# ScalarE's two table loads at other steps of the first pass, in an attention and feed-forward block

## The diff under test

The sine table's load moves from step (2, 12) to (2, 7) and no longer waits for the angles (it reads a column of the identity); the sine from (2, 14) to (2, 13); the square root's table load from (3, 3) to (3, 11). The last two pieces of the angles move on VectorE from (2, 7) and (2, 10) to (2, 9) and (2, 11). The steps in which one engine takes both late halves change with them in groups 2 and 3.

```diff
-FIRST_BOTH_LATE = ((1, 11, 13, 15), (3, 8, 10, 12, 14), (3, 5, 8, 10), (5, 8, 11, 13))
-DVE_BOTH_LATE = ((), (), (12,), (3,))
+FIRST_BOTH_LATE = ((1, 11, 13, 15), (3, 8, 10, 12, 14), (3, 5, 9, 11), (5, 8, 13))
+DVE_BOTH_LATE = ((), (), (7,), (11,))
...
                 def sine_table():
 
-                    act.wait_ge(angles_ready, 1)
-                    nc.scalar.activation(spare_act[:, :], angles[:, 0, 0:1], ACT.Sin)
+                    nc.scalar.activation(spare_act[:, :], ident[:, 0:1], ACT.Sin)
...
-                             ((3, 8), lambda: take_q(3)), ((2, 12), sine_table), ((2, 14), trig), ((3, 3), sqrt_table)])
+                             ((3, 8), lambda: take_q(3)), ((2, 7), sine_table), ((2, 13), trig), ((3, 11), sqrt_table)])
...
-                         + list(zip(((1, 10), (1, 12), (1, 14), (2, 3), (2, 5), (2, 7), (2, 10)),
+                         + list(zip(((1, 10), (1, 12), (1, 14), (2, 3), (2, 5), (2, 9), (2, 11)),
                                     trig_angles(trig))))
```

## What the kernel has to compute

```python
# x: (1, 2048, 128); D = 128, 16 heads of 8
def attn(x):                        # applied to layernorm(x)
    q, k, v = split((x @ w_qkv).reshape(1, 2048, 16, 24))
    w = relu(einsum('bhqd,bhkd->bhqk', q, k) / sqrt(8))
    w = w / (sum(w, axis=-1) + 1e-6)
    y = x + (einsum('bhqk,bhkd->bhqd', w, v) as (1, 2048, 128)) @ w_out + b_out
    return (y - mean(y)) * rsqrt(var(y) + 1e-5) * gamma + beta
def ffn(x):                         # applied to layernorm(x)
    real = x @ cos(theta + theta_noise)
    imag = x @ sin(phi + phi_noise)
    return sqrt(real * real + imag * imag)
x = x + attn(layernorm(x))
x = x + ffn(layernorm(x))
```

## Baseline

| | |
|---|---|
| time, median of 3 | 423.46 us (423.32 to 423.5) |
| profiled execution: its time, its span | 423.44 us, 421.6 us |
| busy: TensorE, VectorE, ScalarE | 412.7 us, 331.6 us, 338.6 us |
| TensorE's share of the chain that ended last | 94% |
| granted TensorE clock, mean | 0.998 |
| undisturbed step of the first pass, TensorE | scores 0.50 us, values 1.06 us, 1.43 us from start to start |
| the two table loads | 1.28 us each, at 88.31 and 98.71 us |
| projection of queries, row means on TensorE | 1.12 us at 80.69, 0.70 us at 112.34 |

### One profiled run, no edit

One profiled execution on the slowest core, in us unless ns is written; L12 is line 12 of the kernel. 1 busy time (PEld: TensorE's weight loads), 2 busy tenths in 40 slices (PEclk: granted clock), 3 DMA queues, 4 the chain that ended last, 5 costly groups with the idle time before them and its releaser, 6 DMA issues.

```text
span 421.6 us, 8980 instructions
## 1 busy us (share of the span) xinstructions
PE 412.7 (98%) x3270; PEld 120.5 (29%) x3270; DVE 331.6 (79%) x652; ACT 338.6 (80%) x594; POOL 48.3 (11%) x62
## 2 busy tenths in 40 slices
PE   8899999999999999999999999999999999999995
PEld 6323222222222322222222322222222322222234
DVE  6776778788688897777778898777788798777856
ACT  2867888888788788888888888788888898888864
POOL 4794000000001000000400000000100100000111
PEclk9999999999999999999999999999999999999999
DMA  5127841001021100101011100101012000000200
GB/s 168 26 51 144 162 106 62 6 13 38 2 60 49 51 2 20 34 0 51 26 51 57 26 27 8 44 2 52 26 50 58 2 26 0 26 2 27 68 2 25
DMA packets 11133, 17.40 MB, mean 41 GB/s; under 512 B 3092, under 2 KB 4756, under 8 KB 10708
## 3 DMA queue, kind: packets, MB, share of 16 engines
q1 hardware_dynamic: 10948, 16.70, 14.7%
q10 hardware_dynamic: 144, 0.13, 0.2%
HBM read 3.86 MB, written 5.10 MB: 21 GB/s over the span
## 4 chain that ended last, share of the span: by engine, by line
PE 94%; DVE 2%; ACT 1%; DMA 1%; POOL 0%; issue 0%; DVEq 0%
PE pv L1101 60%; PE sc L1066 27%; PE pv L1156 2%; PE pv L998 1%; PE pv L1007 1%; PE pv L1019 1%; DMA x_sb<-x_dram 1%; PE pv L1127 1%; PE pv L1108 0%; DVE stats L697 0%; PE sc L1156 0%; PE pv L987 0%; DVE x L923 0%; PE sc L1108 0%; DVE xn L709 0%
## 5 line engine op out<-in xcount | busy, mean ns | idle before, releaser
L1101 PE MATMUL pv<-w_buf,v_sb 128*32 128x512 f32 x2048 | 272.3, 604 | 0.0
L743 DVE TENSOR_SCALAR w_buf<-sc 128x512 f32<-128x512 f32 x256 | 177.0, 691 | 71.5 <-PE sc L1066 62.1
L576 ACT ACTIVATE w_buf<-sc 128x512 f32<-128x512 f32 x256 | 153.3, 599 | 65.4 <-PE sc L1066 64.7
L582 ACT ACTIVATE w_buf<-sc 128x512 f32<-128x512 f32 (+1 forms) x254 | 182.5, 719 | 0.0
L1066 PE MATMUL sc<-q_rep,k_rep 32*128 32x512 f32 x1024 | 133.1, 494 | 0.6 <-ACT w_buf L582 0.6
L748 DVE TENSOR_SCALAR w_buf<-sc 128x512 f32<-128x512 f32 x182 | 125.0, 687 | 0.0
L1066 PEld LDWEIGHTS sc<-q_rep,k_rep 32*128 32x128 f32 x1024 | 51.7, 181 | 214.6 <-ACT w_buf L576 176.5
L1101 PEld LDWEIGHTS pv<-w_buf,v_sb 128*32 128x32 f32 x2048 | 40.4, 108 | 66.6 <-ACT w_buf L582 35.4
L473 POOL TENSOR_TENSOR oT<-o_raw,o_scale 128x512 f32<-128x512 f32 (+1 forms) x4 | 5.1, 1281 | 159.7 <-DMA o_scale<-inverse_dram 99.3
L489 POOL TENSOR_TENSOR mag<-sq 128x256 f32<-128x256 f32 x6 | 4.4, 728 | 77.5 <-ACT sq L622 77.5
L479 POOL TENSOR_TENSOR x<-x,mv 128x512 f32<-128x512 f32 (+1 forms) x5 | 4.4, 871 | 68.4 <-DVE x L840 55.6
(11 more groups left out here) (124 smaller groups left out, 148.1 us busy)
## 6 DMA issues: line engine op xcount, KB each, us to landing
pv_dram<-pv_sb SPq DMA_DIRECT2D x15, 256.0 KB, 2.0
q_rep<-q_hi SPq DMA_DIRECT2D x30, 64.0 KB, 2.1
q_rep<-q_lo SPq DMA_DIRECT2D x30, 64.0 KB, 2.1
k_rep<-k_hi SPq DMA_DIRECT2D x6, 256.0 KB, 4.2
k_rep<-k_lo SPq DMA_DIRECT2D x6, 256.0 KB, 5.4
x_sb<-x_dram SPq DMA_DIRECT2D x3, 256.0 KB, 3.9
o_raw<-pv_dram SPq DMA_DIRECT2D x3, 256.0 KB
o_scale<-inverse_dram SPq DMA_DIRECT2D x3, 256.0 KB
```

Source lines behind the costliest of these rows:

```text
L576: nc.scalar.activation(w_buf[:, s % W_STEPS, 0, :], early[:, 0, :], ACT.Relu).then_inc(relu[0], 2 if none else 1)
L582: nc.scalar.activation(w_buf[:, s % W_STEPS, 2:2 + n, :], late[:, 0:n, :], ACT.Relu).then_inc(relu[0], 1)
L743: nc.vector.tensor_scalar(w_buf[:, s % W_STEPS, 1, :], early[:, 1, :], 0.0, None, ALU.max).then_inc(relu[1], 2 if both else 1)
L1101: last = nc.tensor.matmul(bank[32 * i:32 * i + 32, :], v_sb[:, k, HPG * g + i, :], w_buf[:, s % W_STEPS, i, :], start=(k == 0), stop=(k == ...
```

## A guess before measuring

TensorE was taken to set the pace, at 1.43 us a step in its first pass. The sum was 423.46 - 0.78 + 0.16 = 422.84 us; the forecast was 422.85 us, range 422.5 to 423.35.

## On the chip

Change in run time: -0.13%.

| | before | after |
|---|---|---|
| time, median of 22 runs each | 423.48 us (423.26 to 423.76) | 422.90 us (422.68 to 423.11) |
| profiled execution: its time, its span | 423.44 us, 421.6 us | 422.92 us, 421.1 us |
| busy: TensorE, VectorE, ScalarE | 412.7, 331.6, 338.6 us | 412.2, 332.3, 338.1 us |

The ratio is 0.9987, with a 95% interval of 0.9981 to 0.9993: 0.58 us less, within 0.2% of before and clear of noise. The granted clock was the same (0.998 and 0.999).

The account below looks back on a forecast made before the run.

Parts of the forecast that it names:

- Each load costs TensorE 0.39 us: At the two table loads before the change: late relus lengthen a score group from 0.50 to 0.89 us, 0.78 us together.
- The sine load stands in the step that the projection lengthens: Behind the relu of 79.36: next relu at 81.38, q_hi cast at about 82.35 instead of 82.19, step about 1.06 us longer.
- The hold behind the projection: At 84.17 us, VectorE's q_lo and next relu follow 0.16 us later, so TensorE's hold grows from 0.08 to about 0.24.
- The square-root load fits beside the row means: At the means (0.70 us at 112.34): relu ends at 113.6, TensorE asks for it at 114.2, so nothing is held.
- The angle pieces (VectorE) and the sine (ScalarE) fit into gaps: After steps where ScalarE takes both late halves or has 0.34 us free: they fit, adding nothing to the sum.
- The way to the slower side: Beside query projection: late cast and doubled halves delay VectorE, or cast forces table load (1.3 us more); 424.4 us, chance 0.05.

## Looking back

### Why the prediction was right

The main cause of the measured outcome, 423.48 to 422.90 us: the two table loads each held TensorE, the engine that sets the pace, for 0.38 us before, because the relu behind the load came late and a group of scores waited for its PSUM bank; at their new steps they hold it for nothing. Against that, behind the query projection TensorE is held 0.19 us more. -0.76 + 0.19 = -0.57 us. With the sine load's half of the change alone the kernel took 423.26 us against 423.44 (one hold gone, the other cost paid: -0.18), with the square root's half alone 423.07 us (-0.37).

- Each load costs TensorE 0.39 us, 0.78 together, all on its path. Right: both score groups of 0.89 us became 0.51 us, and nothing of it was lost later. TensorE has 94% of the chain of work that ended last, before and after, and the stretch from 78.8 to 119 us is shorter by 0.57 us, as the whole kernel is.
- The sine load stands in the step that the projection lengthens, so the relu behind it comes at 81.38 us and the cast at 82.35 instead of 82.19. Measured: 81.46 and 82.42. The 2.02 us from relu to relu across a load was read from the trace before and came out the same. TensorE is 0.03 us later here (78.85 against 78.82), and the relu in front of the load 0.08 us (79.44 against 79.36).
- The hold behind the projection grows from 0.08 to 0.24 us. Measured 0.27 (a score group of 0.77 us against 0.50). The term was 0.16 and is 0.19, so it was sized a little low. What it leaves out is about 0.05 us by which the relu in front of the load starts later after its score group: 0.59 to 0.60 us in every step with a load and both late halves on VectorE, before and after (98.09 after 97.49, 110.53 after 109.93), where other relus that wait for TensorE start 0.54 us after theirs (79.36 after 78.82); why is not shown. The cause of the hold was named rightly as the cast for which VectorE waits before its next relu: with VectorE's subtraction of the low part put behind that relu, the hold there went to zero, though it came back one step later as 0.22 us, because an angle piece of 0.42 us stands there too. With that piece moved away as well the kernel took 422.67 us against 423.37 before (-0.70).
- The square-root load fits beside the row means. Right, and for the reasons given: the means lengthen the step by 0.63 us, and ScalarE has neither late half to do there. With ScalarE doing both halves in front of the load at the same place, the kernel took 423.49 us and the score group lasted 1.10 us. The margin was smaller than the prediction made it. It compared the end of the relu (113.6) with TensorE's need (114.2), but the 0.89 us groups before show that TensorE starts some time after the end of the relu that it needs: the relu at 89.72 ended at 90.30, and the second pair of the group at 89.96 would have started at about 90.21 without the hold and started at about 90.60 with it, an estimate of 0.3 us from end to start. By the same working the relu behind the load (112.55 us, ended 113.13) left about 0.24 us to spare before the second pair of the group at 113.42. With ScalarE doing both halves this relu came 0.85 us later, which makes a hold of about 0.6 us (0.59 measured). With one late half on each engine it would come some 0.48 us later and hold TensorE by about 0.24 us; that is an estimate and was not run.
- The angle pieces (VectorE) and the sine (ScalarE) fit into gaps. Right: from the score group at 85.89 us to the one behind the next projection, at 108.42 us, none is over 0.52 us. The piece at step (2, 9) costs nothing where it is: with it moved alone to (2, 5) the kernel took 422.78 us against 423.37 before, the same gain as the change. It would only be in the way of a later low part.
- The way to the slower side, to 424.4 us, did not come about. It had two parts (the prediction prices the second at 1.3 us, which makes 424.1 from its sum of 422.84; the other 0.3 us is not worked out). The first was VectorE behind for several steps from the late cast and its doubled halves: it was idle for 0.64 us before the low part and waited for TensorE again at 86.51 us, and only the one score group was held. The second was a further table load from the cast under the sine tables: the cast followed at 82.42 without one. The Trainium skill's page "ScalarE: Activation LUTs", section "Table sets: the hidden batching unit", says that cheap functions such as relu and copy are in every set; the trace agrees, with relus, casts and copies between the two loads and none of them bringing a third.
- The Trainium skill's page "ScalarE: Activation LUTs", section "What ACT_TABLE_LOAD costs", states about 1283 ns for the load, the same for every set, and about 1380 ns for a drain with it, 2.66 us for a switch. The trace agrees with the first number (1.28 us for both sets) and not with the second: the next relu starts 1.40 us after the load does (80.06 to 81.46), with the small activation between them. Going by the measurement, a switch costs ScalarE 1.4 us here, and less than 0.4 us of it reached TensorE even before the change.

What stays open: how far the remaining 0.3 us between the end of a relu and the start of the scores that need its bank is a signal's way and how far it is the trace's modelling of ends was not tried, nor was the sine load at its new step with a late half left on ScalarE.

### What to carry to other kernels

In a loop that one engine paces, a helper's fixed cost (a table load) costs only the time by which the pacing engine's instruction behind it is lengthened: here 0.38 us of 1.28. To hide it, put it where the pacing engine has extra work and take the helper's shareable work away in the same step. For the square root's load one without the other did not do: beside the row means but with both late halves on ScalarE the kernel took 423.49 us, and in an ordinary step with both late halves on VectorE, as before the change, 0.38 us stayed. Then look for what stands behind the helper in that step: another engine waited for the late cast with its own relu behind it, and half of what the sine load's move gained (0.19 of 0.38 us) was lost in this way.

### What the runs showed of the hardware

A table load took 1.28 us for the sine and for the square-root set, and the next activation followed it at once: 1.29 us from the load's start to that of the 128x1 activation, 0.11 us more to the next relu. Table loads did not slow the activations after them (0.58 to 0.61 us for 128x512 behind the loads, 0.59 or 0.60 for nearly all others).
